# First token rows issued ahead of the weight gathers, one pair's gathers on GpSimd, products of zeros between the pairs of the first mix

### What is the reference?

```python
w = L0_cond_weights[itok_B_1_198]                 # [64, 64, 64], gathered per batch
y = einsum('bct,bcd->bdt', x, w)                  # the mix
g = einsum('th,ih->ti', y, gate_w) * gate_s
u = einsum('th,ih->ti', y, up_w) * up_s
x = x + (einsum('ti,hi->th', silu(g) * u, down_w) * down_s)
H = x @ W.T + scaled adapter of itok_B_0_6        # rank 16
x = x + (quantised(H) @ ternary(weight).T + bias)
```

### What was edited?

SyncE issues the rows of the first three pairs right behind the index table, before it waits for that table; the rows of the fourth pair stand behind its first gather. The two gathers of pair 2 go to GpSimd, ahead of GpSimd's own three small loads, with a semaphore of their own; SyncE and ScalarE keep three gathers each. Behind each pair's products in the first mix TensorE runs two products of zeros.

```diff
-    SP_MIX, ACT_MIX = (0, 2, 4, 6), (1, 3, 5, 7)
-    WARM = 12
+    SP_MIX, ACT_MIX, POOL_PAIR = (0, 2, 6), (1, 3, 7), 2
+    WARM, WARM_BETWEEN = 12, 2
...
+        mixw_pool = sem("mixw_pool")
...
-        def load_mix_weight(eng, c, j):
+        def load_mix_weight(eng, c, j, done=None):
             w = eng.value_load(mix_i[0:1, bass.ds(c * NB + j, 1)], min_val=0, max_val=N_MIX - 1)
             half = slice(C * (j % 2), C * (j % 2) + C)
             eng.dma_start(mixw[half, j // 2, :],
-                          mix_w[bass.ds(w, 1)].rearrange("a c d -> (a c) d")).then_inc(mixw_in[j // 2], 16)
+                          mix_w[bass.ds(w, 1)].rearrange("a c d -> (a c) d")).then_inc(done or mixw_in[j // 2], 16)
...
             sp.dma_start(mix_i[:], mix_idx_dram).then_inc(mix_idx_in, 16)
-            load_first_rows(0)
+            for pair in range(PAIRS - 1):
+                load_first_rows(pair)
             sp.wait_ge(mix_idx_in, 16)
-            for pair in range(PAIRS):
-                load_mix_weight(sp, 0, SP_MIX[pair])
-                if pair + 1 < PAIRS:
-                    load_first_rows(pair + 1)
+            load_mix_weight(sp, 0, SP_MIX[0])
+            load_first_rows(PAIRS - 1)
+            for j in SP_MIX[1:]:
+                load_mix_weight(sp, 0, j)
             load_tile(1)
...
                 for pair in range(PAIRS):
                     pe.wait_ge(xr_first[pair], 16)
-                    pe.wait_ge(mixw_in[pair], 2 * 16)
+                    pe.wait_ge(mixw_pool if pair == POOL_PAIR else mixw_in[pair], 2 * 16)
                     for t in range(KD):
                         mm = mix_products(accs, t, pair)
                         if pair == PAIRS - 1 and t % 2:
                             mm.then_inc(mix_done, 2)
+                    warm(WARM_BETWEEN)
...
-            for _ in range(WARM):
-                pe.matmul(bank[0][:], pe_warm[:, 0:P], pe_warm[:], start=True, stop=True)
+            def warm(n):
+                for _ in range(n):
+                    pe.matmul(bank[0][:], pe_warm[:, 0:P], pe_warm[:], start=True, stop=True)
+            warm(WARM)
...
             pool.memset(reduce_warm[:], 0.0).then_inc(reduce_ready, 1)
+            pool.wait_ge(mix_idx_in, 16)
+            for j in (2 * POOL_PAIR, 2 * POOL_PAIR + 1):
+                load_mix_weight(pool, 0, j, mixw_pool)
             pool.dma_start(vecs[:], vectors).then_inc(small_in, 16)
```

More of the change, by code:

```diff
@@ L458, in mix_ready @@
                 for pair in range(PAIRS):
-                    pe.wait_ge(mixw_in[pair], (c + 1) * 2 * 16)
+                    pe.wait_ge(mixw_in[pair], (c + (pair != POOL_PAIR)) * 2 * 16)
                 pe.wait_ge(silu_done, c * TILES)
```

### What did one profiled run look like?

The page is one execution under the profiler, slowest core; times in us unless marked ns, Lnnn a source line. Parts: engine busy times, 40 slices in busy tenths (PEclk is TensorE's granted clock), DMA queues, the critical chain, the costliest instruction groups (busy, mean ns, idle before and its releaser), DMA issues.

```text
span 667.6 us, 11216 instructions
## 1 busy us (share of the span) xinstructions
PE 652.6 (98%) x3973; PEld 531.9 (80%) x3980; DVE 371.3 (56%) x483; ACT 206.1 (31%) x319; POOL 21.1 (3%) x35
## 2 busy tenths in 40 slices
PE   6999999999999999999999999999999999999996
PEld 4788788787887888878888788887888788887884
DVE  3877745836268261772618545285544746258366
ACT  3663331224221252212422124221422124221251
POOL 2100001000010000100001000000001000010000
PEclk8999999999999999999999999999999999999999
DMA  7684532422034220440205411153102430034202
GB/s 259 217 321 155 85 99 38 90 95 73 1 48 96 75 71 0 66 131 23 71 1 77 141 35 35 16 78 126 66 5 31 63 126 1 0 49 86 88 2 64
DMA packets 94415, 51.86 MB, mean 78 GB/s; under 512 B 75282, under 2 KB 78370, under 8 KB 94130
## 3 DMA queue, kind: packets, MB, share of 16 engines
q1 hardware_dynamic: 93826, 50.55, 29.5%
q10 hardware_dynamic: 464, 0.85, 0.4%
q0 software_dynamic: 96, 0.05, 0.1%
HBM read 41.73 MB, written 9.70 MB: 77 GB/s over the span
## 4 chain that ended last, share of the span: by engine, by line
PE 95%; DVE 1%; SPq 1%; issue 1%; DMA 1%; ACT 0%; POOL 0%; DVEq 0%; ACTq 0%
PE banks L476 47%; PE accs L476 24%; PE banks L527 4%; PE banks L528 4%; PE banks L529 4%; PE banks L567 4%; PE banks L441 2%; PE banks L539 2%; PE banks L559 1%; PE banks L558 1%; PE banks L707 1%; PE accs L707 0%; DMA mixw<-mix_w 0%; SPq L289 0%; DVE y_lo L901 0%
## 5 line engine op out<-in xcount | busy, mean ns | idle before, releaser
L476 PE MATMUL banks<-y_hi,ffn 128*128 128x512 f32 x696 | 272.6, 392 | 2.5 <-issue 1.8
L476 PE MATMUL banks<-y_lo,ffn 128*128 128x512 f32 x696 | 271.0, 389 | 0.0
L476 PEld LDWEIGHTS banks<-y_hi,ffn 128*128 128x128 f32 x696 | 130.7, 188 | 31.2 <-issue 3.7
L476 PEld LDWEIGHTS banks<-y_lo,ffn 128*128 128x128 f32 x696 | 130.7, 188 | 26.9
L476 PE MATMUL accs<-hid_hi,ffn 128*128 128x512 f32 x352 | 137.8, 392 | 0.0
L476 PE MATMUL accs<-hid_lo,ffn 128*128 128x512 f32 x352 | 137.0, 389 | 0.0
L910 DVE SCALAR_TENSOR_TENSOR hid<-banks,vecs,gated 128x512 f32<-128x512 f32 x88 | 65.1, 740 | 92.8 <-PE banks L476 92.7
L809 ACT ACTIVATE hid_hi<-hid 128x512 fp32r<-128x512 f32 x88 | 55.6, 632 | 182.2 <-DVE hid L910 161.2
L800 ACT ACTIVATE gated<-banks,vecs 128x512 f32<-128x512 f32 x88 | 60.5, 687 | 132.4 <-PE banks L476 132.1
L916 DVE TENSOR_TENSOR hid_lo<-hid,hid_hi 128x512 fp32r<-128x512 f32 x88 | 60.9, 692 | 66.8 <-ACT hid_hi L809 66.8
L476 PEld LDWEIGHTS accs<-hid_hi,ffn 128*128 128x128 f32 x352 | 66.1, 188 | 14.1
(11 more groups left out here) (138 smaller groups left out, 525.3 us busy)
## 6 DMA issues: line engine op xcount, KB each, us to landing
xc<-x_cols SPq DMA_DIRECT2D x32, 256.0 KB, 3.6
b_own<-b_split SPq DMA_DIRECT2D x128, 64.0 KB, 2.3
out<-xc SPq DMA_DIRECT2D x32, 256.0 KB, 2.1
xr<-x_rows SPq DMA_DIRECT2D x7, 1024.0 KB, 5.4
a_own<-a_split SPq DMA_DIRECT2D x64, 64.0 KB, 2.4
xc<-ffn_w SPq DMA_DIRECT2D x4, 768.0 KB, 4.2
w_stage<-ffn_w SPq DMA_DIRECT2D x3, 768.0 KB, 5.5
h<-ffn_w SPq DMA_DIRECT2D x3, 768.0 KB, 4.7
```

Of the source, the lines that this page charges most:

```text
L476: mm = pe.matmul(psum, lhs[k][exact], part if exact else part.bitcast(F32), start=first and k == 0 and part is hi[k], stop=last and k == n ...
```

### How fast was the old version?

| what | value |
|---|---|
| measured time, median of 3 | 669.34 us |
| the profiled execution: time, and its span in the profile | 669.39 us, 667.6 us |
| TensorE matmul busy (PE) | 652.6 us, 98% of the span |
| VectorE, ScalarE, GpSimd busy | 371.3, 206.1, 21.1 us |
| chain that ended last: PE, all DMA waits | 95%, 1% |
| first product of the first mix | 6.86 us after the start |
| first product of feed-forward tile 1 | 18.17 us after the start |

### Did it help?

New time over old: 1.0022, so close to no change.

The changed kernel takes 670.84 us (median of 9 runs, 669.27 to 671.78) against 669.0 us for the kernel before on the same chip: a ratio of 1.0022, 95% interval 1.0014 to 1.0031. It is slower by about 1.5 us by this ratio; the medians lie 1.84 us apart. On another chip, in the experiments, the ratio was 1.0014 (1.0004 to 1.0024). The profiled execution took 670.05 us with a span of 668.2 us, and so is one of the shorter ones of this kernel.

The account below looks back on a forecast made before the run. TensorE bounds nearly all the run, the load chain only up to 18.17 us; about 2.5 us of issues removed, less 0.5 and 0.2 us charged, gives 1.8 us less: 667.5 us, range 666.5 to 669.2.

Parts of the forecast that it names:

- The earlier loads: Before tile 1: about 2.5 us of issues removed, 0.5 charged for rows ahead, 0.2 for slower landing; 1.8 us gained.
- mostly fill waits: First mix on TensorE: two products of zeros between pairs, 0.36 us each, would mostly run while TensorE waits.
- The issue times: SyncE's queue: the last gather, which left at 8.89 us before, would leave at about 6.9 us.
- landing behind the rows: SyncE's last gather, 2.22 us to land before, would land 0.2 us slower behind three row transfers.
- GpSimd's own gathers: GpSimd's pair would leave by about 5 us and land 3.7 us later, about with the fourth pair or before.
- the fourth pair's arrival: Start of the run: a microsecond off it saves a microsecond of the run, if tile 1 also arrives earlier.
- a better clock for the first feed-forward products: After the mix: buys little, because the test of tile 1 and its flag release TensorE at 18.17 us.
- The way to be slower that I named: Slow GpSimd lands pair 2 after 12 us, zeros precede the fourth pair's products: about 670.8 us; slower by over 0.2%, chance 0.07.

### Why was the prediction wrong?

I forecast 1.8 us less and the kernel became about 1.5 us slower, 3.3 us off. Two steps of the forecast failed. The products of zeros between the pairs were charged nothing and stood on the chain; by the ratios with and without them (1.0022 and 0.9996) that is about 1.7 us. The earlier loads were put at 1.8 us and brought about 0.3 us, which the runs cannot tell from nothing; that is the other 1.5 us.

**The main cause of the slower time: the products of zeros stand on the chain.** I had said that two between pairs "mostly fill waits". That was read from the trace of before, where the third and fourth pair came one by one. The same change that adds the zeros makes the later pairs arrive together, so no wait is left to fill behind the second and third of them. In the changed kernel's trace these two blocks of zeros take 0.54 us each between pairs. From the start of the second pair's products to the split of the mix there are 2.85 us with zeros and 1.45 without: 1.40 us. The price of a zero product, 0.36 us, was not the mistake (two blocks of two would be 1.44 us by it); their place was. Taking the zeros out alone gave a ratio to the kernel before of 0.9996, interval 0.9987 to 1.0005, where with them it was 1.0022 and 1.0014; the three ratios are from three sets of runs, each against the kernel before on its own chip, and never with and without zeros on one chip. On one chip, twice as many zeros added another 1.30 us. With the loads of before, the same zeros cost nothing (ratio 0.9992, interval 0.9983 to 1.0001), as the fourth pair still had to wait for its gather behind them. With the rows issued ahead, all gathers left where they were and no zeros, the pairs bunched and the ratio was 0.9995 (0.9986 to 1.0004). So it is zeros and bunched arrivals together that lose the time, neither alone.

**The issue times were right, the landings were not.** I put the last gather of SyncE, the queue that issues most of these loads, at 6.9 us, and it left at 6.9. I charged only 0.2 us for landing behind the rows. The traces give for SyncE's gathers, from issue to landing in us, in one execution each:

| kernel | 1st pair | 2nd pair | 3rd pair | 4th pair |
|---|---|---|---|---|
| before | 3.8 | 2.3 | 2.0 | 2.2 |
| changed | 4.3 | 4.6 | on GpSimd | 3.9 |
| changed, repeated | 4.4 | 3.7 | on GpSimd | 3.1 |
| changed, no zeros between pairs | 4.6 | 3.8 | on GpSimd | 3.1 |
| changed, four zeros between pairs | 4.5 | 3.8 | on GpSimd | 3.1 |
| only the rows issued ahead | 5.2 | 4.1 | 3.2 | 2.2 |
| only the third pair's gathers on GpSimd | 3.4 | 3.3 | on GpSimd | 3.1 |

So the last gather took 0.9 to 1.7 us more than before where 0.2 was charged, and the second pair's 1.4 to 2.3 us more. Rows issued ahead are enough to slow the gathers of the first two pairs. They did not slow the last one, which in that kernel left at 8.0 us and not at 6.9. The move to GpSimd alone slowed the second pair's by 1.0 us, with as many rows in front of it as before. How the two shares add up in the changed kernel's last gather is open. GpSimd's own gathers left by 4.8 us, as forecast, and took a median of 4.1 us, no faster than SyncE's. The Trainium skill's page "DMA: Bandwidth & Descriptors", section "Issuing engines are not separate DMA queues", says that transfers issued by different engines run on the same 16 DMA engines, and that spreading the issues saves only sequencer time. The trace fits it: one gather less on SyncE let its last one leave 1.26 us sooner, and the second and last of those that stayed took 3.3 and 3.1 us to land in place of 2.3 and 2.2.

**So the fourth pair's arrival was the wrong place to sum.** I took 1.8 us off the last gather. Even without zeros the mix was ready for the split at 11.02 us in place of 12.01, only 1.0 us sooner, because the second pair's late gather became the bound and three pairs' products stand behind it. Of that 1.0 us the time shows 0.3 us (ratio 0.9996), not separable from nothing.

**Where the rest of a sooner start goes is only partly seen.** TensorE idles once near 78 us and once near 159 us, with nothing waited for in the profile. In the kernel before:

```profile
78.08 0.49 PE L476 MATMUL banks<-y_hi,ffn 128*128 128x512 f32 x1 [1.16 <-issue]
...
159.46 0.49 PE L476 MATMUL banks<-y_hi,ffn 128*128 128x512 f32 x1 [0.68 <-issue]
```

In the changed kernel:

```profile
79.13 0.49 PE L481 MATMUL banks<-y_hi,ffn 128*128 128x512 f32 x1 [0.97 <-issue]
...
160.09 0.49 PE L481 MATMUL banks<-y_hi,ffn 128*128 128x512 f32 x1 [0.27 <-issue]
```

Their sum is 1.84 us before and 1.24 after. These 0.60 us are about what is missing between the 1.22 us by which tile 1 starts later and the 0.6 us by which the profiled span grew (668.2 against 667.6). But the sum varies without the change as well: in the second profile of the changed kernel it was 1.13 + 0.66 = 1.79 us, and without the zeros between pairs 1.55 + 0.55 = 2.10 us. No run moves these gaps alone; what sets them stays open.

**The clock.** I said that a better clock for the first feed-forward products buys little; no run contradicts it, since the test of tile 1 and its flag still release TensorE. Where the clock does matter is in the pairs' own products once they are bunched: 80 of them took 2.45 us at a granted clock of 0.50 (with only the rows issued ahead, so that this also hides part of what that order brings) and 1.43 us at 1.00 (the changed kernel without zeros between pairs). The zeros do not secure it. In the repeat of the changed kernel TensorE idled 2.29 us before the first pair, and from 8 to 10 us the mean granted clock was 0.55, zeros or not; in the version without zeros, after 1.60 us idle, it stayed at 1.00 through the same stretch. The Trainium skill's page "TensorE: Matmul & The Clock Gate", section "What's actually happening", says that the array runs at the lower clock unless recent activity releases it, which fits the fall behind the idle stretch of 2.29 us.

**The way to be slower that I named** (GpSimd's gathers landing after 12 us, and zeros before the fourth pair: 670.8 us) gave the measured time, by luck. Only its half with zeros before the fourth pair came true. GpSimd issued from 3.63 us on, and the third pair's products started at 11.61 us right behind zeros, without a wait for its gathers.

### What carries over to other kernels?

Filler work is free only where a wait stands behind it in the trace of the kernel that will run, not in the one of before; when a change also moves the arrivals, sum the filler as if it were all on the chain (here 1.4 us), and see whether the arrivals still spread. Issuing large transfers ahead of small ones that the same stage needs bought issue time here and paid it back in landing time: with 256 KB transfers ahead, the second pair's 16 KB gather took 4.1 us in place of 2.3. When one arrival is moved, look for the one that becomes the last to be waited for. A change of three parts is best tried part by part: here the move of one pair's gathers off the busiest queue was the only one whose interval left out a ratio of 1 (0.9989, 0.998 to 0.9998), though the other two (0.9992 and 0.9995) are not separated from it.

### What did the runs show of the hardware that was not expected?

- A 16 KB gather does not have one landing time. In the kernel before, SyncE's four took 3.8, 2.3, 2.0 and 2.2 us in order of issue; with the rows ahead and nothing else changed, 5.2, 4.1, 3.2 and 2.2 us. Between two executions whose loads are the same, the second pair's gather varied from 3.83 to 4.64 us.
- The granted clock in the same microseconds (8 to 12 us) of the same kernel was 1.00 in one execution, where TensorE had idled 1.65 us before it, and 0.55 to 0.59 in another, where it had idled 2.29 us; a pair's 32 products took 0.69 us at the one and 1.12 us at the other.
- Such a fall can hit the end: the last 16 products, near 662 us, took 1.07 us in five of the eight profiles, 1.23 us in one and 1.89 us in two, one of them the repeat of the changed kernel, where the granted clock over them was 0.50:

```profile
663.85 1.89 PE L748 MATMUL banks<-q,qw 128*128 128x128 bf16 x16 [0.51 <-DVE q L1013]
```

Whether the two falls are why executions of the changed kernel spread over 669.27 to 671.78 us is not shown. The 9 of the kernel before on that chip spread over 668.78 to 670.01, but 33 of it on another chip over 668.27 to 671.24.
